# A four-layer residual kernel: the last layer with features on partitions, and idle products on TensorE

## The chip, the cores and the metric

The kernel runs on one core of a Trainium2 chip. The metric is the device time of one execution in microseconds; of before there are three runs, with a median of 455.97 (455.94 to 457.34). Lower is better.

## What is computed

The reference takes x, 128 batches of 32 tokens of 128 features, and a vector `cond_8` of 8 numbers for each batch, and adds four layers one after the other:

```python
x = x + L0(x, cond_8)   # mixture of experts: two of eight experts for each batch (softmax, top 2),
                        #   plus a shared MLP; each is  (gelu(x @ gate) * (x @ up)) @ down, inner size 512
x = x + L1(x, cond_8)   # x @ W_base.T + b, plus eight rank-16 adapters weighted by cond_8
x = x + L2(x, cond_8)   # weight of each batch mixed from eight masked weights, plus bias
x = x + L3(x, cond_8)   # one of eight experts for each batch (argmax), see below

def _L3_cond_ref(x, opcode_onehot, W_up, b_up, W_gate, b_gate, W_down, b_down):
    expert = jnp.argmax(opcode_onehot, axis=-1)
    ...
    up = jnp.einsum('bsd,bhd->bsh', x, wu) + bu[:, None, :]
    gate = jnp.einsum('bsd,bhd->bsh', x, wg) + bg[:, None, :]
    hidden = jax.nn.silu(up) * gate
    out = jnp.einsum('bsh,bdh->bsd', hidden, wd) + bd[:, None, :]
```

L3's inner size is 256. Everything is float32, which the kernel keeps by splitting each operand into a high and a low part and adding three products (high by high, low by high, high by low).

## The kernel before, in words

All of x stays in SBUF in one tensor `residual`, features on partitions: column block b holds the 32 tokens of batch b. The program has one instruction list for each engine, written out by hand; semaphores alone order the engines.

**Shared MLP and routing (0 to 96 us).** Eight groups of 16 batches with four chunks of the inner size each. TensorE multiplies, ScalarE applies gelu (`gelu_out`) and makes the high part of the hidden values (`hidden_hi`), VectorE multiplies gate by up and makes the low part (`hidden_lo`). Beside it, GpSimd and ScalarE split the experts' weights, SP moves them to a DRAM tensor `expert_weights_split`, and VectorE works out the tables: which expert each tile takes, which batch each slot holds.

**Routed tiles (103 to 299 us).** 28 tiles of 12 batches, each with one expert. SP copies 1536 KB of split weights for a tile into one of three buffers (L358), GpSimd gathers x by table (L455) and adds the results into `residual` (L465), the other engines work as in the shared MLP, the helper `split_product` (L1143) issuing every product. VectorE has "steps" between the chunks of the first tiles (below `PREPARED` = 8), which prepare the operands of layers 1 to 3 (rows of parts, masks, the split of the biases).

**Layers 1 and 2 (299 to 351 us).** Twelve rounds over groups of 16 batches, two groups in flight. W3, the weights of the last layer, is loaded at their beginning (L393, eight transfers of 384 KB); ScalarE makes six of its eight high parts (L616), VectorE and GpSimd the rest and the low parts (L1051, 128x768 each). The last step of a group adds layer 2 into `residual` (x3).

**The last layer (351 to 455 us).** 38 tiles of `TB3` = 4 batches, 128 tokens. Tokens are on partitions in the result: the stationary operand is x (or the hidden values), the moving one the weights. For a tile GpSimd gathers four batches (`bring3`, L512), ScalarE and VectorE split them; TensorE adds x itself by an identity product (L1365), makes 512 columns of up and gate with the bias by a product with ones (L1369); ScalarE applies SiLU (L658); VectorE multiplies (L1095); TensorE transposes the product (`turn3`, L1376); it is split again and multiplied by W_down (`down3`, L1354). The result, four batches of 32 tokens, goes to SBUF, and SP stores it with four DMAs of 16 KB, one for each batch, to rows that it loads from a table 16 at a time (L402, L410).

The code that the diff touches, with the profile's line numbers:

## Time and profile before

| | |
|---|---|
| median of three runs | 455.97 us |
| profiled execution | 457.12 us, span 455.3 us |
| mean granted clock of TensorE | 0.961 of 2.4 GHz |
| TensorE, share of the span busy | 85% |
| VectorE, GpSimd, ScalarE | 66%, 52%, 48% |
| DMA | 75.54 MB, 48% of 16 engines |
| shared MLP and routing | 0 to 96 us |
| routed tiles | 102.8 to 299.1 us |
| layers 1 and 2 | 299.1 to 351.2 us |
| last layer | 351.2 to 455.3 us |

The span goes from the first to the last instruction; the execution's time has 1.8 us around it. An engine's busy share is a mean over stages of very different kinds, so the stages are read one by one. A granted clock of 1.0 stands for 2.4 GHz, 0.5 for 1.2 GHz. PEld is the loading of stationary operands, which runs beside the products.

### The profile page before, as it was taken

To read this page: it belongs to the slowest core of one execution; us is meant where nothing else is said; L and a number is where in the kernel's file an instruction comes from. 1 tells how busy PE (TensorE), PEld (TensorE's weight loads), DVE (VectorE), ACT (ScalarE), POOL (GpSimd) and SP (SyncE) were. 2 spreads that over 40 slices of the span, in tenths; PEclk is the share of its full clock that TensorE was granted. 3 is DMA by queue.
4 is the path that set the end of the run, shared out by engine and by line. 5 is a ranking of instruction groups with operands and counts; after the bars stand their busy time and mean duration, and the time that the engine had idled before them with its cause. 6 is when DMAs were issued, how large, how long until landed. Compare 5 with 4: busy or idle time off the path is not lost.

```text
span 455.3 us, 10199 instructions
## 1 busy us (share of the span) xinstructions
PE 388.2 (85%) x2284; PEld 330.0 (72%) x2285; DVE 299.8 (66%) x629; ACT 217.2 (48%) x510; POOL 235.3 (52%) x892
## 2 busy tenths in 40 slices
PE   2978869949989999999999999989983989988860
PEld 2656547729867889989999999956762878877750
DVE  3788787654777777767776777785967455554530
ACT  5755546623344455555555555585430344543430
POOL 1644534531647577677777777557894332222100
PEclk9989999987999999999999999998999799999995
DMA  7728787465464687989766676161000011111111
GB/s 271 314 51 289 282 241 313 203 253 237 155 230 172 207 279 266 239 293 311 259 228 233 247 275 226 53 217 63 1 4 2 8 27 27 27 27 25 26 27 28
DMA packets 20692, 75.54 MB, mean 166 GB/s; under 512 B 7516, under 2 KB 12892, under 8 KB 15966
## 3 DMA queue, kind: packets, MB, share of 16 engines
q1 hardware_dynamic: 20672, 75.31, 48.0%
q8 instruction: 9, 0.15, 0.1%
q14 instruction: 11, 0.09, 0.1%
HBM read 59.39 MB, written 15.90 MB: 165 GB/s over the span
## 4 chain that ended last, share of the span: by engine, by line
DVE 30%; PE 20%; ACT 15%; issue 13%; SPq 11%; POOL 4%; DMA 4%; DVEq 1%; POOLq 0%; ACTq 0%
PE ps L1143 16%; DVE ps L881 10%; SPq L410 9%; ACT hidden_hi L586 7%; DVE ps L866 4%; ACT hidden_hi L567 3%; DVE hidden_lo L870 3%; DVE hidden_lo L885 3%; ACT gelu_out L581 2%; DMA expert_weights<-expert_weights_split 2%; ACT w_bot L625 1%; SPq L402 1%; POOL x_lo L494 1%; DMA b<-in_b_layer 1%; PE ps L1365 1%
## 5 line engine op out<-in xcount | busy, mean ns | idle before, releaser
L1143 PE MATMUL ps<-tile_x,expert_weights 128*128 128x384 f32 x672 | 146.3, 346 | 12.1 <-issue 7.1
L1143 PEld LDWEIGHTS ps<-tile_x,expert_weights 128*128 128x128 f32 x672 | 116.3, 190 | 26.0 <-DVE hidden_lo L885 14.4
L465 POOL TENSOR_TENSOR residual<-residual,tile_out 128x32 f32 x336 | 73.6, 258 | 56.2 <-DVE tile_out L891 56.2
L586 ACT CAST hidden_hi<-ps 128x384 fp32r<-128x384 f32 x112 | 53.8, 481 | 94.8 <-DVE ps L881 89.9
L885 DVE TENSOR_TENSOR hidden_lo<-ps,hidden_hi 128x384 fp32r<-128x384 f32 x112 | 62.4, 558 | 49.4 <-ACT hidden_hi L586 47.0
L1143 PE MATMUL ps<-hidden_hi,expert_weights 128*128 128x384 f32 x224 | 75.6, 338 | 1.0 <-DVE hidden_lo L885 1.0
L1143 PE MATMUL ps<-x_hi_lo,shared_weights 128*128 (+1 forms) x192 | 58.0, 430 | 20.2 <-DVE hidden_lo L870 12.0
L455 POOL CAST tile_x<-x_hi_lo 128x64 fp32r x336 | 63.3, 242 | 21.5 <-issue 21.4
L881 DVE TENSOR_TENSOR ps<-gelu_out,ps 128x384 f32<-128x384 f32 x112 | 62.5, 558 | 9.2 <-PE ps L1143 6.9
L1143 PEld LDWEIGHTS ps<-x_hi_lo,shared_weights 128*128 128x128 f32 x192 | 37.2, 201 | 34.6 <-DVE hidden_lo L870 18.7
L581 ACT ACTIVATE gelu_out<-ps 128x384 f32<-128x384 f32 x112 | 55.7, 497 | 6.1 <-PE ps L1143 6.1
L512 POOL COPY tile_x_raw<-residual 128x32 f32 x152 | 25.9, 217 | 50.5 <-DVE tile_x L1103 50.4
L441 POOL TENSOR_TENSOR expert_weights<-weight_stage,expert_weights 128x384 fp32r<-128x384 f32 x32 | 31.9, 1029 | 30.5 <-ACT expert_weights L574 30.5
L1143 PEld LDWEIGHTS ps<-hidden_hi,expert_weights 128*128 128x128 f32 x224 | 42.0, 188 | 1.7 <-DVE hidden_lo L885 1.7
L1143 PE MATMUL ps<-hidden_lo,expert_weights 128*128 128x384 f32 x112 | 37.7, 337 | 0.0
L658 ACT ACTIVATE silu_out<-ps 128x256 f32<-128x256 f32 x38 | 14.6, 385 | 47.4 <-PE ps L1369 47.4
L567 ACT CAST hidden_hi<-ps 128x512 fp32r<-128x512 f32 x32 | 18.8, 587 | 36.7 <-DVE ps L866 34.1
L1143 PE MATMUL ps<-w_hi_lo,tile_x 128*128 x114 | 34.1, 409 | 0.0
L870 DVE TENSOR_TENSOR hidden_lo<-ps,hidden_hi 128x512 fp32r<-128x512 f32 x32 | 22.1, 692 | 16.8 <-ACT hidden_hi L567 16.3
L1095 DVE TENSOR_TENSOR hidden<-silu_out,ps 128x256 f32<-128x256 f32 x38 | 16.0, 420 | 25.2 <-ACT silu_out L658 23.5
L1365 PE MATMUL ps<-identity_zero_identity,tile_x 128*128 128x256 f32 x76 | 18.4, 326 | 12.0 <-DVE tile_x L1103 4.9
L1143 PE MATMUL ps<-hidden_hi,shared_weights 128*128 128x512 f32 x64 | 26.3, 411 | 0.0
(165 smaller groups left out, 614.5 us busy)
## 6 DMA issues: line engine op xcount, KB each, us to landing
expert_weights<-expert_weights_split SPq DMA_DIRECT2D x28, 1536.0 KB, 6.7
expert_weights_split<-expert_weights SPq DMA_DIRECT2D x8, 1536.0 KB, 8.7
weight_stage<-in_w_layer SPq DMA_DIRECT2D x8, 768.0 KB, 5.7
w_hi_lo<-in_w_layer SPq DMA_DIRECT2D x8, 384.0 KB, 6.0
out<-tile_out SPq DMA_DIRECT2D x152, 16.0 KB, 1.4
x_raw<-in_x_feature SPq DMA_DIRECT2D x4, 512.0 KB, 6.1
layer_weight_parts<-w_parts SPq DMA_DIRECT2D x3, 256.0 KB, 7.4
w_stack<-layer_weight_parts SPq DMA_DIRECT2D x2, 384.0 KB
```

Of the source, the lines that this page charges most:

```text
L410: sp.dma_start(out_d[bass.ds(rows[q], 1)].rearrange("b s f -> (b s) f"), osb[q * S:(q + 1) * S, k, :]).then_inc(stored[k], 16)
L441: pool.tensor_tensor(wx[:, e % BUFS, 1, a:b], stage[:, (e + 1) % STAGES, a:b], wx[:, e % BUFS, 0, a:b].bitcast(F32), ALU.subtract).then_in ...
L455: last = pool.tensor_copy(xs[:, par, :, q, :], xt[:, bass.ds(rows[q], 1), :, :].rearrange("p a k s -> p (a k) s"))
L465: last = pool.tensor_tensor(row, row, zs[:, par, q, :], ALU.add)
L512: last = pool.tensor_copy(x3t[:, k, q * S:(q + 1) * S], res[:, bass.ds(rows[q], 1), :].rearrange("p a s -> p (a s)"))
L567: act.copy(hh[:, c, :], bank(2 * c + 1)).then_inc(f_hi, 1)
L581: act.activation(gt[:, c, 0:NT], bank(2 * c, NT), ACT.Gelu_apprx_tanh).then_inc(f_gelu, 1)
L586: act.copy(hh[:, c, 0:NT], bank(2 * c + 1, NT)).then_inc(f_hi, 1)
L870: dve.tensor_tensor(hl[:, c, :], bank(2 * c + 1), hh[:, c, :].bitcast(F32), ALU.subtract).then_inc(f_lo, 1)
L881: dve.tensor_tensor(bank(2 * c + 1, NT), gt[:, c, 0:NT], bank(2 * c + 1, NT), ALU.mult).then_inc(f_mul, 1)
L885: dve.tensor_tensor(hl[:, c, 0:NT], bank(2 * c + 1, NT), hh[:, c, 0:NT].bitcast(F32), ALU.subtract).then_inc(f_lo, 1)
L1143: last = pe.matmul(out, w[a], m[b], start=start and n == 0, stop=stop and n == 2)
```

## The change

The last layer is written with features on partitions, as the other layers are. A tile has `TB3` = 8 batches (256 tokens) and there are 23 of them; the weights are stationary (128x128 pieces), x is the moving operand of 256 columns. The biases are numbers per partition, added by ScalarE in SiLU and in the result, and by VectorE in the multiplication. No transposes of hidden values, identity products or bias products are left.

- Split weights and bias columns stay in SBUF in `w3_hi_lo`; for each tile SP copies the 1541 columns of its expert (789 KB) to one of six buffers, inside SBUF.
- W3 is loaded in routed tiles 4 to 11; ScalarE makes the high and VectorE the low parts in tiles 8 to 15, half an expert (128x384 columns of each part) at a time. Steps of other preparations shift by a tile, and `PREPARED` is 16.
- x in the order of the slots is put into `x3_slots`: SP fills it with the input x (so that unused slots hold numbers), ScalarE copies 16 batches a group to their slots by register (`place`), in the rounds of layers 1 and 2; VectorE copies the last eight.
- GpSimd adds the results, eight per tile, into `residual`; at the end TensorE transposes all of it (32 products), ScalarE and VectorE copy it out of PSUM, and SP stores 256 KB eight times.
- The fillers: 512-column products that nobody reads, 12 at the head, 22 ahead of the routed tiles, 3 and 14 in the last rounds of layers 1 and 2. Two table products and the transposes of the bias rows move behind the 22.

The core of the diff:

```diff
-TB3, TB3_SHIFT = 4, 2
+TB3, TB3_SHIFT = 8, 3
...
-PREP_FIRST, PREPARED = 1, 8
+PREP_FIRST, PREPARED = 1, 16
+W3_FIRST = 8
...
@@ sync
-            for e in range(E):
-                sp.dma_start(w3_raw(e), w3_d[e]).then_inc(ld_w3[e], 16)
...
+            sp.dma_start(x3s[:, 0:B, :], xt_d).then_inc(x3_fill, 16)
+            sp.dma_start(x3s[:, B:, :], xt_d[:, 0:SL3 - B, :]).then_inc(x3_fill, 16)
...
+            sp.wait_ge(w3_lo, 2 * E)
+            sp.wait_ge(biases3, 1)
+            sp.wait_ge(q_mm, (BUFS3 * ROW3 // F) // G + 1)
+            for t in range(T3):
+                if t >= BUFS3:
+                    sp.wait_ge(e_out, finished(t - BUFS3))
+                sp.dma_start(wq[:, t % BUFS3, :].bitcast(F32),
+                             w3[:, bass.ds(expert_of3[t], 1), :].rearrange("p a n -> p (a n)").bitcast(F32)).then_inc(ld_q[t % BUFS3], 16)
...
@@ scalar
+            def place(n):
+                slots = slots_of(n)
+                act.wait_ge(q_x3, n + 1)
+                if n == 0:
+                    act.wait_ge(x3_fill, 32)
+                for j in range(G // 2 if n == NG - 1 else G):
+                    last = act.copy(x3s[:, bass.ds(slots[j], 1), :].rearrange("p a s -> p (a s)"), res[:, n * G + j, :])
+                last.then_inc(placed, 1)
...
+            def tile3(t, j, result=True, more=True):
+                silu(t, j % 2, j % BUFS3)
+                hi3(t, j % 2)
+                if more:
+                    act.wait_ge(e_in, 2 * t + 2)
+                    x3_hi_part(t + 3, j % 3)
+                if result:
+                    result3(t - 2, j % 2, (j - 2) % BUFS3)
...
@@ vector
+            def w3_lo_part(e, half):
+                dve.wait_ge(w3_hi, 2 * e + half + 1)
+                dve.tensor_tensor(w3[:, e, half3(1, half)], w3[:, e, half3(1, half)].bitcast(F32),
+                                  w3[:, e, half3(0, half)].bitcast(F32), ALU.subtract).then_inc(w3_lo, 1)
...
+            def tile3(t, j, more=True):
+                mul3(t, j % 2, j % BUFS3)
+                lo3(t, j % 2)
+                if more:
+                    x3_lo_part(t + 3, j % 3)
...
@@ tensor
+            def keep_busy(n, out, w, m):
+                for _ in range(n):
+                    pe.matmul(out, w, m, start=True, stop=True)
...
+            pe.wait_ge(idle_zero, 1)
+            keep_busy(12, bank(7), idle[:, 0:P], idle[:, :])
...
+            pe.wait_ge(tables, 3)
+            keep_busy(22, bank(7), kb[:, 0:P], kb[:, :])
...
+                if g >= NG:
+                    keep_busy(3 if g == NG else 14, bank(0), kb[:, 0:P], kb[:, :])
...
+            with pe.Fori(0, (T3 - 5) // BUFS3) as i:
+                fills3 = i
+                for j in range(2, 2 + BUFS3):
+                    inner3(BUFS3 * i + j, j)
+                    down3(BUFS3 * i + j - 2, j - 2)
...
+            pe.wait_ge(e_add, T3 + CREDIT)
+            for n in range(NG):
...
+                for w in range(4):
+                    last = pe.transpose(bank(n)[:, w * P:(w + 1) * P], tokens[:, w, :], ident)
```

On TensorE, between the shared MLP and the first routed tile, the list before has the last product of the shared MLP's chunk and at once the first routed one (`tile_x` with `expert_weights`):

```order
L1143 MATMUL ps<-hidden_hi,shared_weights 128x512 [waits f_lo]
L1143 MATMUL ps<-hidden_lo,shared_weights 128x512
L1143 MATMUL ps<-hidden_hi,shared_weights 128x512
L1143 MATMUL ps<-tile_x,expert_weights 128x384 [waits f_gelu,ld_expert0,moe_xs]
L1143 MATMUL ps<-tile_x,expert_weights 128x384 x2
```

In the changed list the 22 fillers, two table products and the transpose of the bias rows stand there:

```order
L1159 MATMUL ps<-hidden_hi,shared_weights 128x512 [waits f_lo]
L1159 MATMUL ps<-hidden_lo,shared_weights 128x512
L1159 MATMUL ps<-hidden_hi,shared_weights 128x512
L1166 MATMUL ps<-constants_bf 128x512 [waits tables_done]
L1166 MATMUL ps<-constants_bf 128x512 x21
L1284 MATMUL ps<-slot_onehot_76,constants_bf 1x184 [waits tables_done]
L1285 MATMUL ps<-constants_bf,slot_bf 1x128
L1288 MATMUL ps<-constants,b_rows 128x40 [waits ld_late]
L1159 MATMUL ps<-tile_x,expert_weights 128x384 [waits f_gelu,ld_expert0,moe_xs]
```

The first routed product stands behind them, and a filler waits for the tables only, not for the weights of the expert.

On VectorE, routed tiles 8 to 15 of the changed list carry two halves of W3's low part each (`w_hi_lo`), one behind the second and one behind the fourth chunk; before, these tiles had no step:

```order
L883 TENSOR_TENSOR hidden_lo<-ps,hidden_hi 128x384 [waits f_hi]
L955 TENSOR_TENSOR w_hi_lo<-w_hi_lo 128x384 [waits w3_hi]
L879 TENSOR_TENSOR ps<-gelu_out,ps 128x384 [waits f_up,f_gelu]
L889 TENSOR_TENSOR tile_out<-ps,slot_weight 128x384 [waits moe_add,f_down]
L883 TENSOR_TENSOR hidden_lo<-ps,hidden_hi 128x384 [waits f_hi]
L879 TENSOR_TENSOR ps<-gelu_out,ps 128x384 [waits f_up,f_gelu]
L883 TENSOR_TENSOR hidden_lo<-ps,hidden_hi 128x384 [waits f_hi]
L955 TENSOR_TENSOR w_hi_lo<-w_hi_lo 128x384 [waits w3_hi]
```

The step stands between the low part of one chunk and the multiplication of the next; both of its operands lie in SBUF.

On SP, the last layer before is a table load and four stores for a tile, of which the first waits for the tile's result:

```order
L402 TENSOR_LOAD slot_row
L408 ISA
L410 ISA [waits l3_out]
L410 DMA out<-tile_out_94 32x128
L410 ISA
L410 DMA out<-tile_out_94 32x128
```

In the changed list SP loads the experts once and issues one copy of weights for a tile, the first six of them behind layer 2's products of five groups:

```order
L393 DMA x_slots<-in_x_feature 128x4096 [waits moe_add,f_down,w1_lo,er_done]
L394 DMA x_slots<-in_x_feature 128x1792
L397 TENSOR_LOAD tile_expert
L406 ISA [waits l2_mm,biases3_in_rows,w3_lo]
L406 DMA tile_weights_86<-w_hi_lo 128x1541
L406 ISA
L406 DMA tile_weights_86<-w_hi_lo 128x1541
```

The four stores of a tile are gone from SP's list; the stores of the output stand at its end, behind all 23 copies.

## Rows read from the trace of the kernel before

**Rows 1.** Windows by stage; the first line names the columns.

```profile
core 0: us, PE busy (x) PEld busy (x) DVE busy (x) ACT busy (x) POOL busy (x), PEclk, DMA share, GB/s
95.70:102.80 7.10, 0.01 (x1) 0.03 (x1) 2.89 (x5) 1.60 (x3) 3.85 (x21) 0.70 0.81 309
102.80:109.00 6.20, 6.20 (x18) 5.75 (x19) 1.68 (x3) 1.46 (x3) 0.62 (x4) 0.51 0.95 404
299.10:351.20 52.10, 41.59 (x489) 29.81 (x488) 41.23 (x58) 22.36 (x39) 35.72 (x40) 0.97 0.18 63
351.20:358.00 6.80, 6.01 (x18) 4.88 (x19) 2.52 (x7) 2.33 (x7) 4.66 (x28) 0.50 0.00 1
380.00:440.00 60.00, 53.28 (x340) 45.94 (x338) 29.93 (x101) 26.70 (x103) 13.65 (x83) 1.00 0.11 27
```

**Rows 2.** Chain of waits, 380 to 420 us: shares, then start and length.

```profile
by line: SPq L410 60.9%; issue 25.3%; SPq L402 7.3%; SPq L414 1.4%; SPq L408 1.3%; ACT silu_out L658 1.0%; DVE hidden_lo L1099 0.8%; DVE hidden L1095 0.8%; DVE tile_out L1107 0.7%; PE ps L1369 0.6%; DVE tile_x L1103 0.2%
...
390.42 0.98 SPq L402
...
400.28 0.98 SPq L402
```

**Rows 3.** DMA issues of the page: count, KB each, median us to landing.

```profile
expert_weights<-expert_weights_split SPq DMA_DIRECT2D x28, 1536.0 KB, 6.7
```

**Rows 4.** Timeline from 94 us, all engines: start, length, engine, line.

```profile
95.99 27.76 SPq L358 DMA_DIRECT2D expert_weights<-expert_weights_split  x5
...
96.86 0.50 DVE L860 COPY slot_weight<-ps 128x336 f32<-128x336 f32 x1
```

**Rows 5.** Windows of single routed tiles, and of 18 of them.

```profile
127.35:136.21 8.86, 7.38 (x38) 6.10 (x37) 6.99 (x15) 3.49 (x8) 5.60 (x24) 1.00 0.53 187
158.98:166.32 7.34, 6.98 (x38) 6.02 (x37) 5.58 (x13) 3.50 (x8) 5.29 (x24) 1.00 0.84 272
179.20:295.58 116.38, 115.84 (x650) 110.77 (x649) 83.61 (x164) 63.02 (x144) 83.40 (x420) 1.00 0.71 241
```

**Rows 6.** Groups by line, VectorE: subtractions that make low parts.

```profile
L1051 DVE TENSOR_TENSOR w_hi_lo<-w_hi_lo 128x768 fp32r<-128x768 f32 x4 | 8.3, 2084 | 0.0
...
L939 DVE TENSOR_TENSOR w_hi_lo<-w_raw,w_hi_lo 128x384 fp32r<-128x384 f32 x1 | 0.6, 602 | 0.0
```

**Rows 7.** Groups by line, all engines: short operations of the kernel.

```profile
L465 POOL TENSOR_TENSOR residual<-residual,tile_out 128x32 f32 x336 | 73.6, 258 | 56.2 <-DVE tile_out L891 56.2
...
L567 ACT CAST hidden_hi<-ps 128x512 fp32r<-128x512 f32 x32 | 18.8, 587 | 36.7 <-DVE ps L866 34.1 <-PE ps L1143 2.0
...
L1095 DVE TENSOR_TENSOR hidden<-silu_out,ps 128x256 f32<-128x256 f32 x38 | 16.0, 420 | 25.2 <-ACT silu_out L658 23.5 <-PE ps L1376 1.7
...
L658 ACT ACTIVATE silu_out<-ps 128x256 f32<-128x256 f32 x38 | 14.6, 385 | 47.4 <-PE ps L1369 47.4
...
L554 ACT ACTIVATE route_scratch<-cond,scalars 128x8 f32<-128x8 f32 x1 | 0.3, 301 | 0.4 <-DVE scalars L720 0.4
...
L556 ACT ACTIVATE scalars<-constants 128x1 f32<-128x1 f32 x1 | 0.2, 202 | 0.0
```

**Rows 8.** Timelines at 353 (POOL), 361 and 320 (TensorE), 292 us (ScalarE).

```profile
353.46 2.62 POOL L512 COPY tile_x_raw<-residual 128x32 f32 x16 [0.22 <-DVE tile_x L1103]
...
361.02 0.28 PE L1354 MATMUL ps<-w_hi_lo,hidden_hi 128*128 x1
...
361.14 0.28 PE L1354 MATMUL ps<-w_hi_lo,hidden_lo 128*128 x1
...
320.20 0.60 PE L1312 MATMUL ps<-constants,layer_tokens 128*128 128x128 f32 x4
...
292.54 0.48 ACT L586 CAST hidden_hi<-ps 128x384 fp32r<-128x384 f32 x1 [0.72 <-DVE ps L881]
...
292.92 0.50 ACT L581 ACTIVATE gelu_out<-ps 128x384 f32<-128x384 f32 x1
```

**Rows 9.** Window of 1 us in the shared stage; columns as in rows 1.

```profile
31.00:32.00 1.00, 1.00 (x4) 0.71 (x4) 0.94 (x3) 0.81 (x2) 0.00 (x0) 0.50 1.18 111
```

More of the change, by code:

```diff
@@ L418, in _ @@
[L418 to L423 removed]
+            sp.dma_start(x3s[:, 0:B, :], xt_d).then_inc(x3_fill, 16)
+            sp.dma_start(x3s[:, B:, :], xt_d[:, 0:SL3 - B, :]).then_inc(x3_fill, 16)
+            _, expert_of3 = nc.values_load_multi_w_load_instructions(
+                expert3[0:1, 0:T3], engines=SP, min_val=0, max_val=E - 1,
+                skip_runtime_bounds_check_because="the table holds experts")
@@ L505, in _ @@
-                if g in W3_LO_ODD:
-                    w3_lo_part(W3_LO_ODD[g])
-            def bring3(t, k, rows):
-                for q in range(TB3):
-                    last = pool.tensor_copy(x3t[:, k, q * S:(q + 1) * S], res[:, bass.ds(rows[q], 1), :].rearrange("p a s -> p (a s)"))
-                last.then_inc(e_x, 1)
-            def slot_batches3(t, tiles):
-                _, rows = nc.values_load_multi_w_load_instructions(
-                    batch3[0:1, bass.ds(TB3 * t, TB3 * tiles)], engines=POOL, min_val=0, max_val=B + TB3 - 1,
-                    skip_runtime_bounds_check_because="the table holds batches and empty ones")
-                return [rows[k * TB3:(k + 1) * TB3] for k in range(tiles)]
@@ L521, in _ @@
[L521 to L535 removed]
+            pool.wait_ge(batches3, 1)
@@ new lines, in _, with add3 @@
+            pool.wait_ge(q_x3, NG)
+            pool.wait_ge(placed, NG)
+            pool.wait_ge(last_placed, 1)
+            def add3(t, par):
+                _, rows = nc.values_load_multi_w_load_instructions(
+                    batch3[0:1, bass.ds(TB3 * t, TB3)], engines=POOL, min_val=0, max_val=BP - 1,
+                    skip_runtime_bounds_check_because="the table holds batches and empty ones")
+                pool.wait_ge(e_out, finished(t))
+                pool.wait_ge(e_add, t + CREDIT)
+                for q in range(TB3):
+                    row = res[:, bass.ds(rows[q], 1), :].rearrange("p a s -> p (a s)")
+                    last = pool.tensor_tensor(row, row, zs3[:, par, q, :], ALU.add)
+                last.then_inc(e_add, 1)
@@ L537, in _ @@
+            with pool.Fori(0, T3 // 2) as i:
+                for par in range(2):
+                    add3(2 * i + par, par)
+            if T3 % 2:
+                add3(T3 - 1, 0)
         @block.scalar
@@ L600, in _, with w3_hi_part @@
                         expert_hi(half // 2, half % 2)
-            with act.Fori(0, T0 - 1) as t:
+            def w3_hi_part(e, half):
+                act.wait_ge(ld_w3[e], 16)
+                act.copy(w3[:, e, half3(0, half)], w3[:, e, half3(1, half)].bitcast(F32)).then_inc(w3_hi, 1)
+            for t in range(W3_FIRST + E):
                 for c in range(4):
@@ new lines, in _ @@
+            act.wait_ge(last_placed, 1)
+            act.wait_ge(placed, NG)
+            for t in range(3):
+                x3_hi_part(t, t)
+            for t in range(2):
+                tile3(t, t, result=False)
+            with act.Fori(0, (T3 - 5) // BUFS3) as i:
+                for j in range(2, 2 + BUFS3):
+                    tile3(BUFS3 * i + j, j)
+            for t in range(2 + (T3 - 5) // BUFS3 * BUFS3, T3):
+                tile3(t, t, more=t + 3 < T3)
+            for t in range(T3 - 2, T3):
+                result3(t, t % 2, t % BUFS3)
```

509 lines of the change are left out of this document (223 added, 286 removed).

## The prediction

> **What bounds the kernel now.** I read the windows by stage first, then in each stage the view that tells what ends its waits. The windows [rows 1] show five stretches. Before the routed tiles TensorE does nothing for 7.10 us while DMA stands at 0.81 of its engines; the first 6.20 us of routed work then run at a granted clock of 0.51, which is the lower of the two levels (1.2 GHz). In the middle of the routed tiles TensorE is busy for 115.84 of 116.38 us [rows 5]: 18 steady tiles of 6.47 us, bound by TensorE. Layers 1 and 2 take 52.10 us with no engine full, and the first 6.80 us of the last layer run at clock 0.50. In the last layer TensorE looks busy (53.28 of 60), but the chain of waits [rows 2] names SP: 60.9% of a 40 us piece is SP's store line, and the load of 16 row numbers (0.98 us) returns every 9.86 us, once for four tiles. One tile of four batches thus costs 2.47 us because SP issues four stores for it, and 38 tiles cost 94. A busy TensorE is the symptom there: what it does has to wait for SP's stores.
>
> **The head and the routed tiles' start.** The 12 products at the head stand before the first shared product and wait for a memset alone; the first shared products wait for operands from other engines, so I count 0. The 22 before the routed tiles start when the tables are final: the weight table is copied at 96.86 for 0.50, so 97.4 [rows 4]. A product of 256 columns comes every 0.12 us at full clock [rows 8], so 512 columns cost 0.23 and 22 of them 5.1: until 102.5, with three small products behind them until about 103. What the routed tile waits for is its weights: SP issues them at 95.99 [rows 4] and such a transfer lands 6.7 later [rows 3], 102.7. So the fillers lie beside a DMA wait, and their price is 0 to +0.3. Their gain: 18 products that took 6.20 at 0.51 [rows 1] take about 3.4: **-2.8**. If the fillers themselves ran at the low clock they would take 10.1, until 107.8, and the tile would end at 111.2 instead of 109.0: +2.2.
>
> **The steps between routed tiles.** Tile 1 gets the four table steps that left the stretch before it (tables of the last layer's slots, and the bias columns, two copies); they are narrow, the nearest row is the table copy of 0.50 for 336 columns at 96.86 [rows 4], and I take 0.3 for each of them, 1.1 on the path; the two bias-split steps that go give 0.3 back: **+0.8**, between 0 and +2. Then the W3 work: its low part goes to VectorE as 16 steps of 128x384, two in each of routed tiles 8 to 15. What such steps cost is seen in tiles that already hold some: the tile with the 0.602 us step of this very shape [rows 6], and two shorter ones, took 7.34, and one with four steps 8.86, against 6.47 [rows 5]. VectorE is busy in them for 5.58 and 6.99, against 83.61 / 18 = 4.64. So 0.94 of steps lengthens a tile by 0.87, and 2.35 by 2.39: the steps are on the chain that TensorE waits for, at 0.93 to 1.02 of their own time. Two of 0.60 per tile at 0.95: 1.14, eight tiles: **+9**. Bounds: 16 at 0.35 per step (ScalarE slack hides some): +5.6; and half of L1051's 2.084 [rows 6] per step (128x768, the same operation and tensor), +16.6. I take the nearest row in shape, L939, and keep the others. ScalarE's 16 casts there hide: it is busy 63 of 116 us. The eight raw loads of W3 add 384 KB to each of eight tiles whose DMA share is 0.71 [rows 5]; a tile then moves 1.92 MB in 7.5 us, 256 GB/s, under the 404 GB/s of 102.80 to 109.00 [rows 1]. Hidden; I keep +2.
> The Trainium skill ("SBUF — State Buffer", "Who interferes with whom") says that a VectorE instruction with two SBUF inputs and a GpSimd instruction exclude each other at the port they share. These steps have two SBUF inputs, and GpSimd adds into the residual in those tiles: by that rule the price is nearer to the 1.04 of L1051's half and the sum would be up to 7 us longer. The row of 0.60 stands in a tile with the same GpSimd adds and speaks against it.
>
> **Layers 1 and 2.** W3's casts and subtractions leave. What comes is placing: for each of eight groups ScalarE loads 16 slot numbers and copies 16 pieces of 128x32 to those slots (VectorE half of the last). The trace has no such copy on ScalarE. The nearest is POOL's gather of the same shape by register, 16 in 2.62: 0.164 each [rows 8]; with 0.4 for the load of numbers, less than half of SP's 0.98 [rows 2], a group costs 3.0. Group 0 can be placed in the middle of the stage, about 323; seven and a half groups (22.7) and ScalarE's remaining casts (3.1) end at 348.9 against 351.2: **-2.5**. Below: 0.10 a copy, 18.3, when the chain of the layers themselves ends at about 345: -6. Above: 0.30, the 128x8 ACTIVATE of 0.301 [rows 7] without overlap, 42.3: +14.
>
> **The last layer.** Before: 351.2 to 455.3, 104.1. After: 23 tiles of 8 batches with features on partitions. Per tile TensorE has 18 products of 256 columns at 0.115 to 0.12 [rows 8]: 2.1. ScalarE: two SiLU of 128x256 (0.385 [rows 7]) with a bias per partition (0.30 against 0.20 in L554 and L556, +0.10), back to back, which on ScalarE overlaps by 0.10 (292.54 and 292.92 [rows 8]): 0.39 each; then it waits for VectorE's product of the second (0.42 [rows 7]); then hidden_hi of 512 columns (0.587, so 0.49), x_hi and the result with its bias (0.29 and 0.39). SiLU ends at 0.87, the product at 1.36, hidden_hi, x_hi and result end at 2.6, and as ScalarE executes in its written order this repeats: **2.6 a tile**. VectorE (2 x 0.45, a 512-column subtraction, a 256-column one) has 2.1, POOL eight adds of 0.258 [rows 7], 2.1 and a load of numbers, the copy of the tile's weights (128 rows of 6,164 B, 789 KB) 2.0 at 404 GB/s [rows 1]; all under 2.6. 22 x 2.6 = 57.2; the first tile 2.2 to its first SiLU; behind the last tile's SiLU 4.1 to its result, POOL's adds 1.7, 32 transposes (four in 0.60 [rows 8]) 4.7, a copy 0.7, the last store 2.8: 14.0. Together 73.4: **-30.7**. The cycle's bounds are 2.1 (TensorE) and 3.1 (POOL with 0.98 for its numbers): -11 and +11. The 17 products ahead of the layer only fill waits of TensorE (9 to 10 us of 52.10 [rows 1]); without them the 6.80 at 0.50 would return, +3.
> SP's stores, the bound of before, shrink to eight of 256 KB; SP is late no more, ScalarE's round is next.
> The Trainium skill ("DMA: Bandwidth & Descriptors", "Where 436 GB/s comes from") gives some 435 GB/s as the ceiling for copies inside SBUF too: by it 1.8 us a tile, under the cycle. No row of before shows such a copy.
>
> **Sum.** -2.8 +0.8 +9 -2.5 -30.7 = -26.2. Against the profiled execution, 457.1 (span 455.3 and 1.8 around it), 430.9; the median of the runs shown is 1.15 lower, so about **430**.
>
> **Rivals.**
> A. Weights pace the last layer: a copy that reads and writes SBUF gets half of the 404 GB/s, 3.9 us a tile. The first copy may start once five groups of layer 2 are done, about two thirds through that stage, 340 in the new frame; 340 + 23 x 3.9 + 14 = 444 of span, **444** on the median's footing. For: 16 DMA engines serve both directions. Against: the six buffers are full before the first tile.
> B. Placing at 0.30 a copy: the end of layers 1 and 2 goes 16 later, **446**. For: addresses in registers, a short instruction each. Against: POOL does it at 0.164.
> C. The fillers don't hold the clock: the routed tiles start late and at the low level (5.0 more) and so does the last layer (3): **438**. For: before 96 TensorE ran at the high level and lost it in a wait of 7 us; the fillers start 1.6 us into that wait. This is also the case that the change doesn't do what it says.
> D. The slower side: the copies inside SBUF run at a small rate. A slice of 1 us with mixed traffic at DMA share 1.18 moved only 111 GB/s [rows 9]: full engines, few bytes. At that rate a tile takes 7.1: 340 + 163 + 14 = 517, **518**. It decides against the change from 4.4 us a tile, (455.3 - 14 - 340) / 23, or 179 GB/s. Against: rows of 6 KB are long, and 1536 KB in 6.7 us [rows 3], 229 GB/s while others move, is above it.
>
> **Chances.** Forecast 0.58, A 0.10, B 0.10, C 0.17, D 0.05. The range: the forecast's own ends are 415 (-6 in layers 1 and 2 with a cycle of 2.1) and 441 (a cycle of 3.1, or W3 and its loads at their upper bounds); C lies inside, A on the upper end; B and D are left out: **415 to 444**. A measurement tells 0.3% from nothing, 1.4 us. Every case but D is faster: 0.94; slower 0.05, and 0.01 for a mixture that lands on 456.
>
> **What would show it.** Right: a clock near 1.0 from the first routed product, which starts at 102.5 to 103.5; tiles 8 to 15 about 1.0 longer than the following ones, with TensorE waiting for hidden_lo behind a W3 step; the first product of the last layer before 357; SiLU, hidden_hi and result filling ScalarE in a round of 2.6; hardly any wait for weights there; under 3 us between the last store's issue and the end. Wrong: TensorE waiting for the weight copies (A, D); placing ending last before the last layer (B); a clock of 0.5 at 103 or at 355 (C); or a chain through POOL's adds, which would make the cycle 3.

## The result and the profile after

The changed kernel takes 437.17 us (median, 436.96 to 438.11) against 456.65 of the kernel before on the same chip: a ratio of 0.9577, 95% interval 0.9553 to 0.9602. The forecast was 430, range 415 to 444. The profiled execution took 438.11, span 436.4: 18.9 less span than before, where the sum said 26.2 less. One run of e12 below, 435.61, is more than 1.5% above the fastest of its kernel, counts as slow and is left out of its numbers.

The windows of the changed kernel by stage (columns as in [rows 1]; the fourth is a piece of the third):

```profile
96.00:103.80 7.80, 5.43 (x27) 2.31 (x26) 1.90 (x4) 0.58 (x1) 4.45 (x24) 1.00 0.72 280
103.80:107.37 3.57, 3.57 (x18) 3.31 (x19) 1.55 (x3) 1.46 (x3) 0.00 (x0) 1.00 1.01 430
305.00:359.56 54.56, 44.62 (x505) 31.56 (x503) 34.35 (x59) 34.14 (x156) 22.81 (x28) 0.93 0.36 144
340.00:345.00 5.00, 5.00 (x81) 3.86 (x79) 3.38 (x5) 2.18 (x15) 1.28 (x1) 1.00 1.01 408
359.56:366.00 6.44, 6.44 (x30) 6.21 (x31) 3.41 (x8) 2.73 (x7) 0.00 (x0) 0.52 0.01 3
366.00:420.00 54.00, 49.66 (x381) 46.01 (x379) 39.70 (x83) 41.34 (x103) 33.90 (x158) 1.00 0.61 249
420.00:436.40 16.40, 6.71 (x38) 6.32 (x38) 3.46 (x5) 3.86 (x8) 5.72 (x27) 0.79 0.34 128
```

The first routed tile runs its 18 products in 3.57 us at clock 1.00, where it took 6.20 at 0.51 [rows 1]: in this profile the fillers take up most of the wait of the first line and the clock holds over the 1.8 us that are left of it (e1 has the other profiles). Layers 1 and 2 are not shorter but longer (54.56 from the last routed result to the first product of the last layer, 51.96 before), and the last layer still begins at half clock (0.52), as before. Copies inside SBUF run at 408 GB/s with the DMA engines full, so the slow copies of rivals A and D don't exist.

The groups of the last layer, of W3 and of placing in the changed kernel (columns as in [rows 7]):

```profile
L506 POOL TENSOR_TENSOR residual<-residual,tile_out 128x32 f32 x184 | 39.6, 252 | 45.1 <-ACT tile_out L675 30.6 <-POOL residual L506 14.5
...
L665 ACT ACTIVATE silu_out<-ps,tile_weights 128x256 f32<-128x256 f32 x46 | 19.5, 479 | 2.7 <-PE ps L1159 2.7
...
L617 ACT COPY x_slots<-residual 128x32 f32 x120 | 15.2, 213 | 10.4 <-issue 10.4
L670 ACT CAST hidden_hi<-ps 128x512 fp32r<-128x512 f32 x23 | 13.5, 587 | 13.7 <-DVE ps L1119 13.7
...
L675 ACT ACTIVATE tile_out<-ps,tile_weights 128x256 f32<-128x256 f32 x23 | 11.0, 478 | 1.8 <-POOL residual L506 1.7
...
L955 DVE TENSOR_TENSOR w_hi_lo<-w_hi_lo 128x384 fp32r<-128x384 f32 x16 | 9.2, 578 | 0.0
```

The copy of a tile's weights on the page (columns as in [rows 3]):

```profile
tile_weights<-w_hi_lo SPq DMA_DIRECT2D x23, 770.5 KB, 3.6
```

SP is gone as a bound: its copies land in 3.6 us and there are six buffers. ScalarE now has the round. SiLU starts of two following tiles lie 2.58 us apart in the steady part (the 22 rounds from 361.28 to 418.19 have a mean of 2.59; 2.6 was forecast), and GpSimd's eight adds of 0.252 (2.0) stand not far below that.

ScalarE's timeline at the end of layers 1 and 2 in the changed kernel (start, length, engine, line, and idle time before it):

```profile
330.23 2.01 ACT L617 COPY x_slots<-residual 128x32 f32 x16 [0.82 <-issue]
...
343.44 2.01 ACT L617 COPY x_slots<-residual 128x32 f32 x16 [2.81 <-issue]
348.84 2.11 ACT L617 COPY x_slots<-residual 128x32 f32 x16 [3.40 <-issue]
352.12 2.00 ACT L617 COPY x_slots<-residual 128x32 f32 x16 [1.17 <-issue]
354.78 2.00 ACT L617 COPY x_slots<-residual 128x32 f32 x16 [0.66 <-issue]
357.46 1.05 ACT L617 COPY x_slots<-residual 128x32 f32 x8 [0.67 <-issue]
358.60 1.02 ACT L655 CAST tile_x<-x_slots 128x256 fp32r<-128x256 f32 x3
```

Placing a group takes 2.01, 0.125 a copy. But the idle times in front of the copies, put down to "issue", grow from 0.8 to 3.4 us and fall back to 0.7, and the last copy ends at 358.5, while layer 2's last addition into `residual` ends at 349.9 (VectorE's timeline):

```profile
349.12 0.75 DVE L1071 SCALAR_TENSOR_TENSOR residual<-ps,b,residual 128x512 f32<-128x512 f32 x1 [0.75 <-PE ps L1344]
```

What stands in that idle time is the load of 16 slot numbers (L606). The view of that line in two pieces, 334.5 to 339 and 344 to 350 us (count, shortest/median/longest in ns):

```profile
L606 ACTq TENSOR_LOAD <-batch_slot x1: 1015/1015/1015, 336.3 to 336.3; - x1
```

```profile
L606 ACTq TENSOR_LOAD <-batch_slot x1: 3747/3747/3747, 345.0 to 345.0; - x1
```

1.0 us while DMA is quiet, 3.7 while the weight copies fill it. So the idle products ahead of the last layer end long before their work is wanted; TensorE's timeline (last column: its idle time before):

```profile
348.91 3.19 PE L1166 MATMUL ps<-constants_bf 128*128 128x512 bf16 x14
359.56 2.69 PE L1159 MATMUL ps<-tile_x,tile_weights 128*128 128x256 f32 x11 [7.46 <-issue]
```

The end of the program, all engines:

```profile
418.19 0.84 ACT L665 ACTIVATE silu_out<-ps,tile_weights 128x256 f32<-128x256 f32 x2
...
421.05 1.72 POOL L506 TENSOR_TENSOR residual<-residual,tile_out 128x32 f32 x8 [0.47 <-POOL residual L506]
...
423.01 1.71 POOL L506 TENSOR_TENSOR residual<-residual,tile_out 128x32 f32 x8 [0.24 <-POOL residual L506]
424.96 1.71 POOL L506 TENSOR_TENSOR residual<-residual,tile_out 128x32 f32 x8 [0.24 <-POOL residual L506]
...
426.72 5.74 PE L1429 MATMUL ps<-constants,residual 128*128 128x128 f32 x32 [4.77 <-POOL residual L506]
```

From the last tile's SiLU to GpSimd's last add it takes 8.5 us, of which GpSimd alone needs 5.6 for three tiles, one behind the other.

### The profile page after: what moved, and what is told of

The parts are those of the page before. It is cut to its first block, busy times and chain, and to the rows that moved or that the text cites. A ratio compares the mean times of both kernels' runs of the same rounds, so it can differ in the third digit from the quotient of the medians.

```text
span 436.4 us, 9420 instructions
## 1 busy us (share of the span) xinstructions
PE 385.1 (88%) x2287; PEld 321.9 (74%) x2289; DVE 300.3 (69%) x587; ACT 243.7 (56%) x607; POOL 239.2 (55%) x917
## 4 chain that ended last, share of the span: by engine, by line
DVE 34%; issue 19%; ACT 18%; PE 16%; POOL 6%; POOLq 3%; DMA 1%; DVEq 1%; SPq 1%; ACTq 0%
DVE ps L879 14%; PE ps L1159 11%; ACT hidden_hi L564 10%; POOL residual L506 5%; DVE ps L864 4%; ACT hidden_hi L545 3%; DVE hidden_lo L883 3%; DVE hidden_lo L868 3%; ACT gelu_out L559 2%; DVE w_hi_lo L955 2%; PE ps L1335 2%; POOLq L498 1%; ACT w_bot L628 1%; PE ps L1429 1%; DMA b<-in_b_layer 1%
## 5 line engine op out<-in xcount | busy, mean ns | idle before, releaser
L1159 PE MATMUL ps<-tile_x,expert_weights 128*128 128x384 f32 x672 | 148.6, 345 | 10.4 <-DVE hidden_lo L883 8.0
L1159 PEld LDWEIGHTS ps<-tile_x,expert_weights 128*128 128x128 f32 x672 | 113.8, 188 | 28.7 <-DVE hidden_lo L883 23.5
L460 POOL TENSOR_TENSOR residual<-residual,tile_out 128x32 f32 x336 | 76.0, 264 | 62.3 <-DVE tile_out L889 62.3
L450 POOL CAST tile_x<-x_hi_lo 128x64 fp32r x336 | 63.0, 239 | 18.2 <-issue 18.1
L506 POOL TENSOR_TENSOR residual<-residual,tile_out 128x32 f32 x184 | 39.6, 252 | 45.1 <-ACT tile_out L675 30.6
L1159 PEld LDWEIGHTS ps<-x_hi_lo,shared_weights 128*128 128x128 f32 x192 | 36.9, 199 | 27.3 <-DVE hidden_lo L868 16.6
L1159 PE MATMUL ps<-tile_x,tile_weights 128*128 128x256 f32 x276 | 40.6, 300 | 11.5 <-issue 7.5
L1159 PEld LDWEIGHTS ps<-tile_x,tile_weights 128*128 128x128 f32 x276 | 36.6, 202 | 15.6 <-issue 15.1
L868 DVE TENSOR_TENSOR hidden_lo<-ps,hidden_hi 128x512 fp32r<-128x512 f32 x32 | 22.1, 692 | 17.5 <-ACT hidden_hi L545 17.1
L1124 DVE TENSOR_TENSOR hidden_lo<-ps,hidden_hi 128x512 fp32r<-128x512 f32 x23 | 15.9, 692 | 15.0 <-ACT hidden_hi L670 15.0
L864 DVE TENSOR_TENSOR ps<-gelu_out,ps 128x512 f32<-128x512 f32 x32 | 22.1, 690 | 2.6 <-PE ps L1159 2.1
```

The source lines that it names most:

```text
L450: last = pool.tensor_copy(xs[:, par, :, q, :], xt[:, bass.ds(rows[q], 1), :, :].rearrange("p a k s -> p (a k) s"))
L460: last = pool.tensor_tensor(row, row, zs[:, par, q, :], ALU.add)
L506: last = pool.tensor_tensor(row, row, zs3[:, par, q, :], ALU.add)
L864: dve.tensor_tensor(bank(2 * c + 1), gt[:, c, :], bank(2 * c + 1), ALU.mult).then_inc(f_mul, 1)
L868: dve.tensor_tensor(hl[:, c, :], bank(2 * c + 1), hh[:, c, :].bitcast(F32), ALU.subtract).then_inc(f_lo, 1)
L1159: last = pe.matmul(out, w[a], m[b], start=start and n == 0, stop=stop and n == 2)
```

## The experiments

Each was run in five rounds beside the kernel before; the numbers are medians and the ratio to that kernel with its interval. The changed kernel's own is 437.17.

**e1, no idle products ahead of the routed tiles.**

```diff
             pe.wait_ge(tables, 3)
-            keep_busy(22, bank(7), kb[:, 0:P], kb[:, :])
```

> The changed kernel without the 22 idle products ahead of the routed tiles. Theory (they keep the clock high through the wait for the expert's weights): the first routed tile's 18 products fall back from 3.57 us to about 6.2, as before, all later tiles move with it, +2.6: about 439.8. Rival 1 (they do nothing that the late table products behind them don't do alone): 437.2. Rival 2 (they and the table products behind them delay the tile, which starts 1.0 later than before): it starts at 102.8 and gains that 1.0 back, 438.8.

438.63 (0.960, 0.9583 to 0.9617). The windows of the wait and of the first routed tile:

```profile
96.00:102.42 6.42, 0.00 (x1) 0.03 (x1) 0.69 (x1) 0.51 (x1) 4.45 (x24) 0.64 0.89 330
102.42:108.70 6.28, 6.28 (x19) 5.80 (x20) 1.68 (x3) 1.46 (x3) 0.00 (x0) 0.55 0.96 407
```

The tile takes 6.28 at 0.55 again. From its first product to the last routed result it is 203.8 us here, 201.2 in the changed kernel and 201.2 in e4: 2.6 us, as the theory has it. The table products stand in e1 too and don't hold the clock, so rival 1 falls. For rival 2: the tile started at 102.42 without the fillers, but at 102.52 with them in e4, so no delay by them shows; in the changed kernel's profile the weights were issued 1.0 later than before (96.95 against 95.99) and landed 1.0 later.

In the medians 1.5 of the 2.6 shows and the intervals overlap. The profiles of the other runs tell more. Eleven of them have the fillers, and in each TensorE waits 1.5 to 2.0 us between the last product ahead of the tile and the tile's first one. In six (the changed kernel, e2, e4, e5, e9, e12) the tile's first 3.57 us run at 1.00; in the other five (e3, e6, e8, e10, e11) they run at 0.52 to 0.72, as in e11:

```profile
102.03:105.60 3.57, 3.57 (x11) 3.29 (x12) 0.56 (x1) 0.51 (x2) 0.00 (x0) 0.52 1.02 434
```

So the fillers don't hold the clock in every execution; the length of the wait behind them doesn't tell the two kinds apart, and what does is open.

**e2, no idle products at the head and ahead of the last layer.**

```diff
-            keep_busy(12, bank(7), idle[:, 0:P], idle[:, :])
...
-                if g >= NG:
-                    keep_busy(3 if g == NG else 14, bank(0), kb[:, 0:P], kb[:, :])
```

> The changed kernel without the 12 idle products at the head and without the 3 and 14 ahead of the last layer. Theory: those ahead of the last layer end at 352.1 and TensorE then waits 7.5 us for placing, so the layer starts at the low clock with them or without; the head waits for VectorE's routing: 437.2, within 0.7. Rival (either group holds the clock for work that counts): 439 or more. Rival 2 (the head's group delays the first shared products, the shared stage is 1.0 longer than before): 436.2.

438.30 (0.9589, 0.957 to 0.9608): not to be told from the changed kernel, 0.4 outside what was expected. The first product of the last layer stands at 359.84 (359.56 with them). The last layer's first 4 us run at 0.52 without the products and at 0.50 with them, so the theory's reason is shown for that group; no worth of either group shows in the time. The profile of e2 has 1.4 us more from the last routed result to that product (55.95 against 54.56), but they arise in the first rounds of layers 1 and 2, ahead of the 3 and 14 products left out.

**e3, weight copies only after placing.**

```diff
             sp.wait_ge(q_mm, (BUFS3 * ROW3 // F) // G + 1)
+            sp.wait_ge(placed, NG)
```

> The changed kernel in which SP issues the copies of weights for the last layer only when ScalarE has placed all its batches. Theory (ScalarE's loads of 16 slot numbers, 1.0 us when DMA is idle, took 3.3 and 3.7 while six copies moved 410 GB/s): all eight loads take 1.0 to 1.2, placing ends 5 us sooner, near 353.3, the first copy lands 2.3 later, first product near 356.5 instead of 359.6: 434. Rival (the loads are slow for a reason of ScalarE's own): placing ends at 358.5 as it did, the first product comes at 361, 438.7.

436.92 (0.9564, 0.9548 to 0.958). All eight loads of numbers, and TensorE's first product of the last layer:

```profile
L607 ACTq TENSOR_LOAD <-batch_slot x8: 1006/1022/1232, 329.3 to 351.5; - x8
```

```profile
358.15 2.93 PE L1160 MATMUL ps<-tile_x,tile_weights 128*128 128x256 f32 x12 [5.56 <-DMA tile_weights<-w_hi_lo]
```

The theory's first half is shown: no load above 1.23 us, and placing ends at 353.7 instead of 358.5. Its second half failed: the first product comes 4.5 instead of 2.3 us behind the last placing. The first copy lands 4.2 after its issue; later in the layer, where SP issues one copy at a time, most land in 3.5. So the 2.3 was too short to begin with, and at most 0.7 is due to the six issued together. TensorE waits for DMA instead of ScalarE, and only 0.3 us are left of the gain.

**e4, ScalarE's order in a tile.**

```diff
                 silu(t, j % 2, j % BUFS3)
-                hi3(t, j % 2)
                 if more:
                     act.wait_ge(e_in, 2 * t + 2)
                     x3_hi_part(t + 3, j % 3)
                 if result:
                     result3(t - 2, j % 2, (j - 2) % BUFS3)
+                hi3(t, j % 2)
```

> The changed kernel with one block of ScalarE's list moved: in a tile of the last layer the cast of x and the result stand between SiLU and the cast of the hidden values, where ScalarE waits 0.58 us for VectorE. Theory (ScalarE's written order sets the round of 2.58): ScalarE's round falls to 2.0, and TensorE's 18 products (2.1) or GpSimd's adds (1.96) are next, 2.2 a tile: 22 x 0.38 = 8.4 less, about 429. Rival (the round trip SiLU, product, high part, low part, next products of the same bank sets it): the high part starts 0.15 to 0.3 later, the round stays at 2.58 or grows to 2.7: 437 to 440.

433.71 (0.949, 0.9466 to 0.9515): 3.5 less, where 8 were expected. ScalarE's order did set 2.58; the round is 2.47 now, which makes 2.4 of the 3.5 in 22 rounds. The chain of waits from 375 to 400 us, and GpSimd's timeline:

```profile
by line: DVE ps L1119 33.6%; ACT hidden_hi L670 26.2%; issue 19.3%; DVE tile_x L1128 12.3%; DVEq L1116 3.0%; DVEq L1128 2.9%; DVE hidden_lo L1124 2.2%; DVEq L1141 1.5%; DVEq L1123 0.3%
```

```profile
385.24 1.94 POOL L506 TENSOR_TENSOR residual<-residual,tile_out 128x32 f32 x8 [0.54 <-POOL residual L506]
387.75 1.91 POOL L506 TENSOR_TENSOR residual<-residual,tile_out 128x32 f32 x8 [0.58 <-POOL residual L506]
```

Two things come out at 2.47: VectorE's list (it waits 0.66 for the high part inside a tile), and GpSimd with 1.93 of adds and 0.55 of idle time, in which a load of eight numbers ends (0.85 to 1.3 us, begun beside the adds). Which of the two sets the round, e8 and e11 ask.

**e8, all three orders.** ScalarE as in e4, and:

```diff
                 mul3(t, j % 2, j % BUFS3)
-                lo3(t, j % 2)
                 if more:
                     x3_lo_part(t + 3, j % 3)
+                lo3(t, j % 2)
...
             with pool.Fori(0, T3 // 2) as i:
+                rows = batches_of(2 * i, 2)
                 for par in range(2):
-                    add3(2 * i + par, par)
+                    add3(2 * i + par, par, rows[par * TB3:(par + 1) * TB3])
```

> The changed kernel with ScalarE's block moved as in e4, VectorE's subtraction for the next x moved ahead of the low part of the hidden values, where it waits 0.66 us for ScalarE, and GpSimd loading the numbers of 16 batches for two tiles at once. Theory (in e4's round of 2.47 VectorE's list, product 0.87, wait for the high part, low part, next x, and GpSimd's 1.92 of adds with 0.55 of loading, come out the same): with both shortened TensorE's 2.1 is next, about 2.15 a tile, 22 x 0.32 = 7 under e4, 427. Rival (TensorE's wait for the low part two tiles back sets 2.47 too): 433.

443.20 (0.9687, 0.9657 to 0.9716): slower than the changed kernel by 6. Neither theory nor rival. The waits from 370 to 415 us (total, times, longest), and GpSimd's loads of 16:

```profile
POOL residual L509 <- issue: 15.2, 7, 2.4
ACT tile_out L679 <- POOL residual L509: 10.9, 8, 1.9
```

```profile
L498 POOLq TENSOR_LOAD <-slot_batch x8: 2224/2281/2301, 372.2 to 414.4; - x8
```

The load of 16 takes 2.2 us and stands alone on GpSimd's path, 2.2 idle for every two tiles; ScalarE's result then waits for GpSimd.

**e11, e8 with the loads of eight.** The first two edits of e8.

> e8 with GpSimd's loading as it was, 8 numbers a tile. Theory (e8 got slow by one load of 16 numbers, 2.2 us on GpSimd's path, where two loads of 8 cost 0.55 each; with those GpSimd's 1.92 + 0.55 sets 2.47 as in e4): 433.5, as e4. Rival 1 (VectorE's new order is what cost): 440 or more. Rival 2 (GpSimd's round in e4 is only waiting for others): 430 or less.

433.99 (0.9519, 0.9498 to 0.9539): the theory's time, but not its round. In its profile SiLU starts lie 2.13 to 2.25 us apart for 14 rounds, and from 376 to 394 TensorE is busy for 18.00 of 18.00 us; only then do five rounds of 2.7 to 3.2 follow, in which GpSimd is behind. The mean is 2.37, and the last layer is 72.7 us long against 73.4 in e4; in the two profiles this is made up for by the first routed tile, whose first 3.57 us ran at 0.52 here and at 1.00 in e4. The chain of waits from 375 to 405:

```profile
by line: POOL residual L506 46.3%; issue 33.3%; POOLq L498 9.6%; POOLq L506 8.4%; POOLq L509 1.0%; POOLq L503 1.0%; POOLq L501 0.7%
```

So VectorE's list set e4's 2.47. With ScalarE's and VectorE's lists in order TensorE's 2.14 is next, and GpSimd, with its additions and loads, rules the end of the layer. e8 differs from e11 only in its one larger load for two tiles, and that was what made e8 slow.

**e5, GpSimd places three groups.** (GpSimd also gets a `place` of its own like ScalarE's, not printed here.)

```diff
...
+                if g - 3 in (3, 5):
+                    place(g - 3)
+            place(NG - 1)
...
-                if g >= 3:
+                if g - 3 in (0, 1, 2, 4, 6):
                     place(g - 3)
-            place(NG - 1)
```

> The changed kernel with three of the eight groups (3, 5 and half of 7) placed by GpSimd, which has nothing to do after 342 us, and ScalarE placing the other five. Theory (ScalarE's queue of placing, 2.0 us of copies and 1.0 to 3.7 of loading numbers a group, ends last before the last layer; layer 2 itself ends at 349.9): placing ends near 351.5, the first product comes 6 to 7 us sooner, behind idle products that end at 352.1, so at the high clock: 430. Rival (GpSimd's part in layers 1 and 2 is late because of its placing, or loads of numbers are slow on it too): 434 to 437.

433.46 (0.9483, 0.9454 to 0.9512): 3.7 less, 0.5 outside the rival's range and 3.5 from the theory. GpSimd's loads of slot numbers, from 345 to 350 and from 350 to 352.5 us:

```profile
L482 POOLq TENSOR_LOAD <-batch_slot x1: 3942/3942/3942, 345.5 to 345.5; - x1
```

```profile
L482 POOLq TENSOR_LOAD <-batch_slot x1: 1053/1053/1053, 351.4 to 351.4; - x1
```

Both engines' loads are slow while copies run (3.9) and quick without (1.05), so the first product comes at 354.9, not at 352.

**e6, no subtractions for W3's low part.**

```diff
-                    if n >= 0 and n % 2: w3_lo_part(n // 4, n // 2 % 2)
...
-            sp.wait_ge(w3_lo, 2 * E)
+            sp.wait_ge(w3_hi, 2 * E)
```

> The changed kernel without VectorE's 16 subtractions that make the low part of W3 in routed tiles 8 to 15; the raw weights stand in the low part's place, so the output is another. Theory (the tiles grew by 0.75 to 0.95 us because of them): 6.6 less, 430.6, and each of tiles 8 to 15 takes its 6.45 again. Rival (ScalarE's casts of W3 and the loads lengthen these tiles as well): 2 to 4 us of it stay, 433 to 435.

434.17 (0.9482, 0.9443 to 0.952), six runs from 431.66 to 437.62. From one routed result to the next, six of the tiles from 7 to 15 take 6.3 us (7.3 with the steps), two take 9.73 and 11.76. With ScalarE's casts still in them, the six show that the casts hide; the rival has the time but not the reason. The chain of waits over the first of these, in the slowest of the runs:

```profile
182.26 11.22 DMA expert_weights<-expert_weights_split
...
193.60 11.21 PE ps L1158 x54
...
204.97 12.93 DMA expert_weights<-expert_weights_split
```

Four of the experts' transfers take 11.2 to 13.6 us, where those of the same tiles take 8.0 to 9.1 in the changed kernel, and TensorE waits. So the steps cost 1.0 a tile, and part of what their absence gives comes back as a wait for DMA.

**e12, W3's loads and casts out of the routed tiles too.**

```diff
-                if 4 <= t < 4 + E:
-                    sp.dma_start(w3_raw(t - 4), w3_d[t - 4]).then_inc(ld_w3[t - 4], 16)
...
             sp.dma_start(x3s[:, B:, :], xt_d[:, 0:SL3 - B, :]).then_inc(x3_fill, 16)
+            for e in range(E):
+                sp.dma_start(w3_raw(e), w3_d[e]).then_inc(ld_w3[e], 16)
+                sp.dma_start(w3[:, e, 0:W3].bitcast(F32), w3_d[e]).then_inc(ld_w3[e], 16)
...
-            sp.wait_ge(w3_lo, 2 * E)
+            for e in range(E):
+                sp.wait_ge(ld_w3[e], 32)
...
-                    if t >= W3_FIRST and c % 2 == 0:
-                        w3_hi_part(t - W3_FIRST, c // 2)
```

> e6 without W3's other work in the routed tiles: the eight loads stand behind the last tile (each written to the high and the low place, raw, so the output is another), ScalarE's casts are gone. Theory (in e6 the loads of W3, 384 KB beside 1536 KB of experts in each of eight tiles of 6.3 us, push the experts' loads back, which cost 3.4 and 5.5 us in two tiles of its profile and spread its six runs over 431.7 to 437.6): the tiles stay at 6.3 to 6.6 us, 430 to 431 with a spread under 2 us. Rival (the transfers of layer 2's weights in those tiles are enough once the tiles are short): single tiles of 9 us and more again, 432 to 437.

431.58 (0.9477, 0.9444 to 0.951), five runs from 428.34 to 433.49. The profiled execution, the fastest, has tiles of 6.3 to 6.8 and one of 6.98: nine tiles in 57.85 us, against 65.07 in the changed kernel. The runs lie 5.2 us apart, nearly as far as the 6.0 of e6, where the theory wanted under 2, so the loads of W3 are not the whole cause of the spread. The traces point to the rival's transfers: the slow loads of experts are those of tiles 12 to 16, which SP issues among six `w_stack` transfers for layers 1 and 2 (L374, tiles 11 to 16). They take 8.6 to 10.0 us in e12 without any load of W3, and 7.2 to 10.0 in the kernel before, against 6.2 to 7.3 for all others behind the first three. No run leaves those six out, so the cause is not shown.

**e7, the kernel before with half its stores.**

```diff
-STORED = 16 * TB3
+STORED = 16 * 2
...
-                for q in range(TB3):
+                for q in range(2):
```

> The kernel before, storing two of the four batches of each tile of the last layer (half of the output is not written). Theory (SP's four stores a tile set its 2.47 us): SP needs 1.4 a tile, and the next is TensorE, 53.28 of 60 us busy, 2.2 a tile: 38 x 0.27 = 10 less, 446. So a third of the last layer's gain is the stores' and the rest is the new form's. Rival (TensorE's work sets the round already): 455 or more.

442.08 (0.9667, 0.9633 to 0.97), 14.9 less than the kernel before beside it (456.96), where 10 were expected. The chain of waits from 380 to 420 us, to be set beside [rows 2]:

```profile
by line: PE ps L1143 31.3%; PE ps L1354 16.5%; PE ps L1365 15.6%; PE ps L1369 10.6%; PE ps L1376 7.1%; issue 5.4%; DVE hidden L1095 5.1%; ACT silu_out L658 4.9%; PE ps L1382 2.1%; DVE hidden_lo L1099 0.8%; DVE tile_x L1103 0.7%
```

SP's store line, 60.9% of the chain before, is not in it; TensorE has 83%. A tile costs 2.16 us (four SiLU in 8.65), as the 2.2 said. It is over half of what the last layer gained in the changed kernel, not a third. But TensorE and ScalarE waited little for SP before: by the starts of SiLU a tile cost them 2.25 on average. With its 2.47 a tile SP fell behind with the stores. These are the last SiLU before and in e7:

```profile
437.86 0.39 ACT L658 ACTIVATE silu_out<-ps 128x256 f32<-128x256 f32 x1 [1.00 <-PE ps L1369]
```

```profile
433.77 0.38 ACT L658 ACTIVATE silu_out<-ps 128x256 f32<-128x256 f32 x1 [0.95 <-PE ps L1369]
```

The span ends 17.5 us behind this start before, and 6.6 in e7.

**e9 and e10, the parts together.** e9 has the edits of e4 and e5, and:

```diff
                 if t >= BUFS3:
                     sp.wait_ge(e_out, finished(t - BUFS3))
+                elif t == 2:
+                    sp.wait_ge(placed, NG)
```

> The changed kernel with GpSimd's share of placing (e5), ScalarE's block moved (e4), and SP issuing only two of the first six weight copies before placing is done, so that the flood of 410 GB/s through SBUF lasts some 4 us instead of 12. Theory (loads of numbers are slow only while copies run): all loads after 344 take about 1.0 on ScalarE and GpSimd, the first product comes about 3 us sooner than in e5, near 352, and with e4's gain of 3.5 the time is 427 to 428. Rival (the last group's own placing is the end, not its load): 430, the plain sum of e4 and e5.

427.94 (0.9377, 0.9354 to 0.940): faster than both kernels, 9.2 under the changed one and 2 more than e4 and e5 add up to. The theory's reason is there too: the loads of ScalarE and GpSimd that start after 343 take 1.02 to 1.05, and the last layer's first product comes at 350.99. e10 is e9 without the 3 and 14 idle products:

> The kernel of e9 without the 3 and 14 idle products ahead of the last layer. Theory (they are worth something only when TensorE's wait behind them is short, which it now is): the first tiles of the last layer run at the low clock for 6 us and the time is 1.5 to 3 us above e9. Rival (a wait of 1 to 3 us already loses the clock): same as e9, within 0.7.

429.04 (0.9392, 0.9369 to 0.9415). The first 4 us of the last layer, from its first product, in e9 and in e10:

```profile
350.99:354.99 4.00, 3.06 (x24) 2.85 (x24) 2.21 (x6) 2.57 (x8) 0.00 (x0) 1.00 0.97 391
```

```profile
353.73:357.73 4.00, 4.00 (x21) 4.00 (x22) 1.55 (x4) 1.81 (x6) 0.00 (x0) 0.57 0.97 391
```

The clock is 1.00 with the products, whose gap to the first product is 0.58 us in e9, and 0.57 without them, after a wait of 3.60: they hold it once the gap behind them is short. In time that is 1.1 us, less than the 1.5 expected, and the intervals overlap. Of the profiles' 3.1 us of difference 2.7 arise ahead of the last layer, in the routed tiles and in rounds of layers 1 and 2 that come before the products left out; the last layer is 72.9 us long with the products and 73.3 without. Shown is the clock, not the gain.

## Why the prediction was right, and where its sum was not

The direction, the range and the mechanism of the main term were right; the sum was 7.3 too good, in these terms of the span. The measured terms run from mark to mark: the result of routed tile 0, of tile 6, of tile 15, the first product of the last layer, the end. W3's term was 2.4 too dear, which by luck took that much off the other misses.

| term | forecast | measured |
|---|---|---|
| first routed tile | -2.8 | -2.2 |
| table steps in the first tiles | +0.8 | +1.3 |
| W3's low part, eight tiles | +9 | +6.6 |
| layers 1 and 2, placing | -2.5 | +2.6 |
| last layer | -30.7 | -27.3 |

- **First tile and fillers.** The tile's own gain is as forecast (6.20 to 3.57), though only six profiles of eleven have it (e1); it began 1.0 later in this one, and the products behind it gained another 0.6. Ahead of the last layer the step failed: the fillers were to keep the layer's start at the high clock, but a wait of 7.5 us came behind them.
- **W3.** The steps are on the chain, but less of them is felt than [rows 5] let expect: against before, two of 0.578 lengthen a tile by 0.83, 0.72 of their time, not 0.95. Against the same list without them (e6) it is 1.0, 0.87 of their time; the rest is that these tiles take 6.3 there and took 6.5 before, for a reason that no run tests. The price of 1.04 a step, which the prediction held against its own, doesn't show. Eight of the 16 steps run beside no GpSimd instruction, at 0.55, and eight beside its adds, at 0.60 to 0.61; of those adds one in each tile takes 0.57 instead of 0.25, and none does in e6. This agrees with the rule of the Trainium skill ("SBUF — State Buffer", "Who interferes with whom") that such a step contends with a GpSimd instruction that reads SBUF. Only the price is small: 0.06 for VectorE, and 0.32 for GpSimd, which has time to spare. All 16 steps (shortest, median and longest in ns):

```profile
L955 DVE TENSOR_TENSOR w_hi_lo<-w_hi_lo x16: 547/576/611, 171.7 to 226.4; 128x384 fp32r<-128x384 f32 x16
```

- **Placing** is the step that failed. The copies were dearer in the forecast than on the chip (0.164 against 0.125). The Trainium skill ("ScalarE: Activation LUTs", "What ACT_TABLE_LOAD costs") would have given about 0.12, an estimate from its fixed and per-element figures and its overlap; the trace agrees (0.125 apart, 0.213 each). The load of 16 numbers, set at 0.4, takes 1.0 with DMA quiet. The two errors cancel, so that a group costs 3.0 as forecast, by luck. What the forecast left out is that two of the loads take 3.3 and 3.7 while copies run, 5.0 more than 1.0 each (e3, e5). The first group was on time: its load starts 23.8 us after the last routed result, where 23.9 were forecast. Placing ended 53.5 us after the last routed result instead of 49.8, and the first product comes 1.1 behind it, after a cast of x. That is 8.6 and 9.7 after layer 2's last addition, so rival B's place was right, with another price. The layers themselves did about what the forecast's lower bound (-6) has: 44.9 us from the last routed result to the last addition. The 1.0 stood in the trace of before, in GpSimd's loads of 16 numbers for the last layer (the shortest is one of eight):

```profile
L516 POOLq TENSOR_LOAD <-slot_batch x10: 571/1054/1113, 348.7 to 420.2; - x10
```

- **The last layer's round** was exact (2.58 for 2.6) and for the reason given. Its pieces came out near the forecast's too (two SiLU 0.84 for 0.87, the wait for VectorE 0.59 for 0.49), and moving ScalarE's block shortens it (e4). SP as the bound of before is shown by e7, not as a wait of TensorE in each tile, as the prediction put it, but as stores that are 17.5 us behind the last SiLU at the end.
- **The end** was 18.2 from the last SiLU instead of 14.0: GpSimd is three tiles from its end when TensorE stops (1.6 more), the transposes take 5.7 instead of 4.7, at a clock of 0.66 after a wait of 4.8, and 1.0 and 0.4 more go to the last result and the last store.
- **Rivals.** A and D fell at 408 GB/s. C holds for the last layer, and for the first routed tile in five of eleven profiles. A chain through GpSimd's adds, named as a sign of error, shows at the end of the layer once ScalarE and VectorE are put in order (e11).

## What to carry to other kernels

Where small-table addresses are loaded into registers, count the load as an instruction of about a microsecond, and of two to four beside bulk copies, on the engine that waits for it, and put it ahead of such copies. Filler products are to end where the work behind them begins: with 0.6 us between the clock held (e9), with 1.5 to 2.0 in six profiles of eleven, with 3.8 to 7.5 in none of nine; find the wait that ends last there first. In a round that several engines share, write each engine's list so that it has other work where it waits for a neighbour, and then look for the next engine before counting the gain.

## What the runs showed of the hardware that was not expected

- A load of 16 numbers into registers takes 1.0 us on ScalarE and GpSimd with DMA quiet and 3.1 to 3.9 us while copies inside SBUF run (408 GB/s in the changed kernel). On GpSimd, beside the copies of the last layer (DMA share 0.69 in e8), it takes 2.2 to 2.3 us. A load of eight takes 0.57 to 1.8 beside such copies and 0.57 behind them.
- Copies inside SBUF with rows of 6 KB, read and written there, reach 406 to 427 GB/s, as loads from memory do (404 [rows 1], 430 in the first routed tile).
- With routed tiles 1 us shorter, TensorE waits in e6's profile for experts' loads of 11.2 to 13.6 us, all issued beside `w_stack` transfers. The runs of e6 lie 6.0 us apart; that such waits spread them is not shown.
- A VectorE subtraction with both inputs in SBUF beside GpSimd's adds costs VectorE 0.06 us and one of the adds 0.32.
